# Hybrid block on eight cores: attention values' product in three fp32r terms, FP4 codes rounded by an addition on ScalarE, reordered instruction streams

### Which function is being tuned?

```python
def attn_a(x, W_spin, b_spin, W_global, W_J, beta):
    s = einsum('bni,oi->bno', x, W_spin) + b_spin
    global_influence = einsum('bmd,od->bmo', mean(s, axis=1), W_global)
    energy_fields = einsum('bnd,od->bno', s, W_J)
    affinities = softmax(einsum('bnd,bmd->bnm', energy_fields, s) / sqrt(256), axis=-1)
    local_field = einsum('bnm,bmd->bnd', affinities, s)
    return tanh(beta * (s + global_influence + local_field))

def fp4_quant_dequant(x):                 # blocks of 16, E2M1 grid
    scale = maximum(max(abs(xb), axis=-1) / 6.0, 1e-12)
    xn = xb / scale
    q = GRID[searchsorted(MID, abs(xn))] * sign(xn) * scale

def ffn(x, w_gate, w_up, w_down):         # fp4_linear quantises both operands
    return fp4_linear(silu(fp4_linear(x, w_gate)) * fp4_linear(x, w_up), w_down)

def attn_b(x, A_log, B, C, D, W_delta, b_delta):
    delta = softplus(x @ W_delta.T + b_delta).mean(-1)
    h_t = exp(delta_t * -exp(A_log)) * h_(t-1) + delta_t * (x_t @ B.T)
    y = h @ C.T + D * x

x = x + attn_a(layernorm(x)); x = x + ffn(layernorm(x))
x = x + attn_b(layernorm(x)); x = x + ffn(layernorm(x))
```

### Which lines change?

- The attention values' product is taken in three fp32r terms. ScalarE writes the high halves of the probabilities and of the values; VectorE subtracts them from PSUM and writes the low halves. ScalarE still writes the fp32 values as well, for the sum on GpSimd.
- The FP4 code is written as a 32-bit integer by an Identity activation with a bias of 1.5 * 2^29, an fp32 value at which the addition rounds to multiples of 64. GpSimd reads the lower half of each integer as bf16. All shifts of VectorE and their semaphores are gone, and so are the 16-bit weight buffers.
- For the two down-projection weight groups, the small product that fills the padding now comes before the large one, which waits for it.
- Two buffers of the state-space layer share memory with buffers of attention.
- Two activation-table loads stand at the head of ScalarE's stream, and the step that takes exp of `A_log` stands ahead of the first weight code. The streams of all engines but the DMA queue are in a new order.

```diff
@@ -30,8 +31,8 @@
 UP_Q = 2.0 ** 80
 
 
-TO_CODE = (1.0 + 2.0 ** -16) / 64.0
-CODE_SHIFT = 6
+TO_CODE = 1.0 + 2.0 ** -16
+ROUND_64 = 1.5 * 2.0 ** 29
...
@@ -136,23 +137,24 @@
         sumT = sb("sumT", [P, C])
         stok, gi, sg = sb("stok", [P, T, D]), sb("gi", [P, D]), sb("sg", [P, T, D])
         nmax, rsum, rinv = sb("nmax", [P, T]), sb("rsum", [P, T]), sb("rinv", [P, T])
-        prob, probT = sb("prob", [P, 2, N]), sb("probT", [P, 2, T, P])
+        prob, probT_hi, probT_lo = sb("prob", [P, 2, N]), sb("probT_hi", [P, 2, T, P], F32R), sb("probT_lo", [P, 2, T, P], F32R)
+        stok_hi, stok_lo = sb("stok_hi", [P, T, D], F32R), sb("stok_lo", [P, T, D], F32R)
 
 
         xn, xq = sb("xn", [P, DEPTH, D]), sb("xq", [P, DEPTH, D])
-        xk = sb("xk", [P, DEPTH, D], U16)
...
@@ -217,6 +220,9 @@
 
         def upper(ap):
             return ap.bitcast(U16).rearrange("p (n h) -> p n h", h=2)[:, :, 1]
+
+        def code_of(ap):
+            return ap.bitcast(BF16).rearrange("p (n h) -> p n h", h=2)[:, :, 0]
 
         def w_size(k):
...
-                pool.wait_ge(w_shift_done, k + 1)
+                pool.wait_ge(w_code_done, k + 1)
                 pool.wait_ge(w_scale_done, k + 1)
-                last = nc.gpsimd.tensor_tensor(blocks(wst[k][:, 0:n]), blocks(wk[k][:, 0:n].bitcast(BF16)),
-                                               per_block(wscale[:, k, 0:nb], nb), ALU.mult)
                 if k >= N_GU:
 
-                    last = twice(wst[k], wk[k], wscale[:, k])
-                last.then_inc(w_q_done, 1)
+                    twice(wst[k], wst[k], wscale[:, k]).then_inc(w_twice_done, 1)
+                    pool.wait_ge(w_twice_done, k - N_GU + 1)
+                nc.gpsimd.tensor_tensor(blocks(wst[k][:, 0:n]), blocks(code_of(wst[k][:, 0:n])),
+                                        per_block(wscale[:, k, 0:nb], nb), ALU.mult).then_inc(w_q_done, 1)
 
             def f_y(i):
...
@@ -545,6 +552,8 @@
                 bank = (G[2], DN)[k]
                 nc.scalar.activation(stok[:, 2 * k:2 * k + 2], bank.rearrange("p (t d) -> p t d", d=D),
                                      ACT.Copy).then_inc(a_stok_done, 1)
+                nc.scalar.activation(stok_hi[:, 2 * k:2 * k + 2], bank.rearrange("p (t d) -> p t d", d=D),
+                                     ACT.Copy).then_inc(a_stok_high, 1)
 
             def a_gi():
                 act.wait_ge(a_gi_ready, 1)
@@ -563,7 +572,7 @@
                 act.wait_ge(a_probT_ready, t + 1)
                 if t >= 2:
                     act.wait_ge(a_av_ready, t - 1)
-                nc.scalar.activation(probT[:, t % 2], H[t % 2].rearrange("p (m n) -> p m n", n=P),
+                nc.scalar.activation(probT_hi[:, t % 2], H[t % 2].rearrange("p (m n) -> p m n", n=P),
                                      ACT.Copy).then_inc(a_probT_done, 1)
 
             def a_tanh(t):
...
@@ -579,7 +588,10 @@
             def w_code(k):
                 n = w_size(k)
                 act.wait_ge(w_y_done, k + 1)
-                nc.scalar.activation(wk[k][:, 0:n], upper(wst[k][:, 0:n]), ACT.Copy, scale=TO_CODE).then_inc(w_code_done, 1)
+                if k == 0:
+                    act.wait_ge(const_set, 3)
+                nc.scalar.activation(wst[k][:, 0:n].bitcast(I32), upper(wst[k][:, 0:n]), ACT.Identity, bias=round_c[:],
+                                     scale=TO_CODE).then_inc(w_code_done, 1)
 
             def w_copy(i):
                 whole, high, _ = w_at(i)
@@ -590,7 +602,8 @@
                 act.wait_ge(x_y_done, n + 1)
                 if n >= DEPTH:
                     act.wait_ge(x_q_done, n - DEPTH + 1)
-                nc.scalar.activation(xk[:, n % DEPTH], upper(xn[:, n % DEPTH]), ACT.Copy, scale=TO_CODE).then_inc(x_code_done, 1)
+                nc.scalar.activation(xk[:, n % DEPTH], upper(xn[:, n % DEPTH]), ACT.Identity, bias=round_c[:],
+                                     scale=TO_CODE).then_inc(x_code_done, 1)
 
...
@@ -663,48 +677,48 @@
                 nc.scalar.activation(dA[:, t], S[0][0:NS, P:2 * P], ACT.Exp, scale=1.0 / D).then_inc(s_dA_done, 1)
 
 
+            load_exp_tanh()
+            load_exp_ln()
             a_norm(0)
             a_lnT(0)
             a_norm(2)
             a_lnT(1)
-            load_exp_ln()
             a_sT(0)
             a_sT(1)
+            s_expA()
             w_code(0)
             a_eT(0)
             a_stok(0)
+            a_eT(1)
             w_code(1)
-            a_eT(1)
+            a_stok(1)
+            w_copy(0)
             a_exp(0)
-            w_copy(0)
+            w_copy(1)
             a_gi()
             w_code(2)
+            a_probT(0)
             w_code(3)
-            w_copy(1)
-            a_stok(1)
-            s_expA()
-            a_probT(0)
+            w_code(4)
+            w_copy(2)
             a_exp(1)
-            w_copy(2)
-            w_code(4)
-            a_tanh(0)
             w_copy(3)
             a_exp(2)
+            a_tanh(0)
+            w_copy(4)
             a_probT(1)
-            w_copy(4)
+            a_exp(3)
+            a_probT(2)
+            x_norm(0)
             w_copy(5)
...
@@ -834,9 +848,6 @@
                 n = T + t
                 dve.wait_ge(x_code_done, n - DEPTH + 1)
                 normalise(normX, n, t, xn[:, n % DEPTH])
-
-            def shift(ap):
-                return nc.vector.tensor_scalar(ap, ap, CODE_SHIFT, None, ALU.logical_shift_left)
 
             def bias(norm, g, w):
 
...
@@ -878,10 +889,6 @@
                 nc.vector.scalar_tensor_tensor(at, at, DOWN_V, per_block(winv[:, k, 0:nb], nb), ALU.mult,
                                                ALU.mult).then_inc(w_y_done, 1)
 
-            def w_shift(k):
-                dve.wait_ge(w_code_done, k + 1)
-                shift(wk[k][:, 0:w_size(k)]).then_inc(w_shift_done, 1)
-
             def a_stats(t):
                 dve.wait_ge(x_loaded[t // 2], 16)
                 stats(normA, t, t)
...
@@ -895,6 +902,19 @@
             def a_nmax(t):
                 dve.wait_ge(a_score_ready, t + 1)
                 nc.vector.tensor_reduce(nmax[:, t:t + 1], S[t % 2], AX_X, ALU.max, negate=True).then_inc(a_nmax_done, 1)
+
+            def a_stok_rest(k):
+                dve.wait_ge(a_stok_high, k + 1)
+                bank, at = (G[2], DN)[k], slice(2 * k, 2 * k + 2)
+                nc.vector.tensor_tensor(stok_lo[:, at], bank.rearrange("p (t d) -> p t d", d=D), stok_hi[:, at].bitcast(F32),
+                                        ALU.subtract).then_inc(a_stok_low, 1)
+
+            def a_prob_rest(t):
+                dve.wait_ge(a_probT_done, t + 1)
+                if t >= 2:
+                    dve.wait_ge(a_av_ready, t - 1)
+                nc.vector.tensor_tensor(probT_lo[:, t % 2], H[t % 2].rearrange("p (m n) -> p m n", n=P),
+                                        probT_hi[:, t % 2].bitcast(F32), ALU.subtract).then_inc(a_prob_low, 1)
 
             def a_rinv(t):
                 dve.wait_ge(a_exp_done, t + 1)
...
@@ -1014,11 +1030,6 @@
                 s = n % DEPTH
                 dve.wait_ge(f_s1_done, k + 1)
                 nc.vector.reciprocal(hinv[:, s, at], hs1[:, s, at]).then_inc(f_inv_done, 1)
-
-            def f_shift(i):
-                n, part = divmod(i, 2)
-                dve.wait_ge(f_code_done, i + 1)
-                shift(hk[:, n % DEPTH, PARTS[part]]).then_inc(f_shift_done, 1)
 
             def f_add(n):
                 t = n % T
...
@@ -1081,136 +1092,127 @@
             a_bias(1)
             w_max(0)
             w_s1(0)
+            w_max(1)
             w_inv(0)
+            w_s1(1)
             w_y(0)
-            w_max(1)
+            w_inv(1)
             w_max(2)
-            w_s1(1)
             w_s1(2)
-            w_inv(1)
-            w_shift(0)
             w_y(1)
             w_max(3)
             w_max(4)
+            w_inv(2)
             w_s1(3)
-            w_shift(1)
             w_s1(4)
-            w_inv(2)
+            w_y(2)
             w_inv(3)
+            a_nmax(0)
+            a_stok_rest(0)
             w_inv(4)
-            a_nmax(0)
-            w_y(2)
             w_y(3)
             w_y(4)
-            w_shift(2)
             w_lo(0)
+            w_lo(1)
+            a_stok_rest(1)
+            a_prob_rest(0)
             a_nmax(1)
-            w_lo(1)
+            a_nmax(2)
+            w_lo(2)
             a_rinv(0)
-            w_lo(2)
-            w_shift(3)
-            w_shift(4)
+            a_mix(0)
...
@@ -1406,19 +1394,22 @@
                 if t == 0:
                     pe.wait_ge(a_gi_done, 1)
                 elif t >= 2:
-                    pe.wait_ge(a_probT_done, t - 1)
+                    pe.wait_ge(a_prob_low, t - 1)
                 for m in range(T):
                     last = nc.tensor.transpose(H[t % 2][:, m * P:(m + 1) * P], prob[:, t % 2, m * P:(m + 1) * P], ident[:])
                 last.then_inc(a_probT_ready, 1)
 
             def a_av(t):
```

(180 more changed lines are left out.)

133 lines of the change are left out of this document (51 added, 82 removed).

### Where does the old version spend its time?

One profiled execution on the slowest core, in us unless ns is written; L12 is line 12 of the kernel. 1 busy time (PEld: TensorE's weight loads), 2 busy tenths in 40 slices (PEclk: granted clock), 3 DMA queues, 4 the chain that ended last, 5 costly groups with the idle time before them and its releaser, 6 DMA issues.

```text
span 111.7 us, 1906 instructions; the slowest of 8 cores (111.3 to 111.7 us)
## 1 busy us (share of the span) xinstructions
PE 103.3 (92%) x552; PEld 80.3 (72%) x552; DVE 90.1 (81%) x278; ACT 66.0 (59%) x159; POOL 61.4 (55%) x101
## 2 busy tenths in 40 slices
PE   6997799999999599999999999997799999999990
PEld 2346587655768387788988977873467887899990
DVE  0348999956997799996999995889699999998641
ACT  4025948499597559684554289727468374684410
POOL 4060037509890343357369899876622459998600
PEclk9999999999999999999999999999999999999999
DMA  1899991000000000000000000000000000000112
GB/s 49 254 245 277 304 319 46 0 0 0 9 0 0 3 0 0 0 0 6 0 0 3 0 0 0 6 3 0 0 0 0 0 0 0 9 0 3 47 47 94
DMA packets 2458, 4.81 MB, mean 43 GB/s; under 512 B 400, under 2 KB 912, under 8 KB 2448
## 3 DMA queue, kind: packets, MB, share of 16 engines
q1 hardware_dynamic: 2448, 4.70, 13.6%
HBM read 4.17 MB, written 0.52 MB: 42 GB/s over the span
## 4 chain that ended last, share of the span: by engine, by line
PE 67%; ACT 11%; DVE 9%; POOL 4%; DMA 4%; issue 3%; DVEq 0%; POOLq 0%
PE gu_ps L1481 27%; PE dn_ps L1519 9%; PE dn_ps L1421 5%; PE h_ps L1499 4%; PE side_ps L1519 4%; DMA X<-in_x_dram 4%; PE side_ps L1358 3%; PE side_ps L1401 3%; ACT L497 2%; ACT sT L535 1%; ACT wk L582 1%; PE h_ps L1411 1%; POOL xq L368 1%; PE gu_ps L1433 1%; ACT lnT L527 1%
## 5 line engine op out<-in xcount | busy, mean ns | idle before, releaser
L1481 PE MATMUL gu_ps<-wgu_hi,xT_hi 128*128 128x512 f32 (+1 forms) x48 | 15.5, 403 | 0.5 <-DVE xT_lo L974 0.5
L341 POOL TENSOR_TENSOR wst<-wk,wscale 128x1024 f32<-128x1024 bf16 (+2 forms) x5 | 9.1, 1811 | 12.5 <-DVE wk L839 12.5
L353 POOL TENSOR_TENSOR h<-h,hinv 128x512 f32<-128x512 f32 (+1 forms) x16 | 12.3, 789 | 4.7 <-DVE hinv L1016 4.7
L379 POOL TENSOR_TENSOR hq<-hk,hs 128x512 f32<-128x512 bf16 (+1 forms) x16 | 12.6, 798 | 3.3 <-DVE hk L839 3.3
L1481 PE MATMUL gu_ps<-wgu_hi,xT_lo 128*128 128x512 f32 (+1 forms) x48 | 14.1, 376 | 0.0
L1481 PE MATMUL gu_ps<-wgu_lo,xT_hi 128*128 128x512 f32 (+1 forms) x48 | 14.1, 375 | 0.0
L610 ACT ACTIVATE silu<-gu_ps 128x256 f32<-128x256 f32 (+1 forms) x24 | 8.7, 365 | 6.8 <-PE gu_ps L1481 6.7
L368 POOL TENSOR_TENSOR xq<-xk,xs 128x256 f32<-128x256 bf16 x8 | 5.0, 622 | 11.7 <-DVE xk L839 11.7
L1519 PE MATMUL dn_ps<-wd_hi,hT_hi 128*128 128x256 f32 x36 | 10.6, 295 | 0.2 <-DVE hT_lo L981 0.2
L626 ACT ACTIVATE hT_hi<-h_ps 128x512 fp32r<-128x512 f32 (+1 forms) x16 | 7.5, 486 | 4.9 <-PE h_ps L1499 4.9
L1481 PEld LDWEIGHTS gu_ps<-wgu_hi,xT_lo 128*128 128x128 f32 x48 | 8.9, 188 | 1.5
(11 more groups left out here) (161 smaller groups left out, 269.7 us busy)
## 6 DMA issues: line engine op xcount, KB each, us to landing
wst<-in_w_gate_up_dram SPq DMA_DIRECT2D x2, 512.0 KB, 7.3
wst<-in_w_down_dram SPq DMA_DIRECT2D x2, 352.0 KB, 10.0
X<-in_x_dram SPq DMA_DIRECT2D x2, 256.0 KB, 4.0
out_dram<-X SPq DMA_DIRECT2D x4, 128.0 KB, 1.8
params<-in_small_dram SPq DMA_DIRECT2D x1, 400.0 KB, 10.7
wst<-in_w_gate_up_dram SPq DMA_DIRECT2D x1, 384.0 KB, 9.2
wdlT<-in_w_delta_t_dram SPq DMA_DIRECT2D x1, 272.0 KB, 10.4
wspT<-in_w_spin_t_dram SPq DMA_DIRECT2D x1, 256.0 KB, 4.6
```

The costliest lines, as they stand in the source:

```text
L341: last = nc.gpsimd.tensor_tensor(blocks(wst[k][:, 0:n]), blocks(wk[k][:, 0:n].bitcast(BF16)), per_block(wscale[:, k, 0:nb], nb), ALU.mult)
L353: nc.gpsimd.tensor_tensor(blocks(h[:, s, at]), blocks(h[:, s, at]), per_block(hinv[:, s, b0:b1], b1 - b0), ALU.mult).then_inc(f_y_done, 1)
L379: last = nc.gpsimd.tensor_tensor(blocks(hq[:, s, at]), blocks(hk[:, s, at].bitcast(BF16)), per_block(hs1[:, s, b0:b1], b1 - b0), ALU.mult)
L1481: last = nc.tensor.matmul(gu_ps[:, to], left[:, n % DEPTH, c], right[:, c, to], start=(k == 0 and c == 0), stop=(k == 2 and c == C - 1))
```

### How long did it take before?

| what | before |
|---|---|
| median of 3 runs | 113.79 us (113.75 to 113.87) |
| profiled execution, its own time | 113.47 us |
| span of the profiled execution, slowest core | 111.7 us |
| span of all 8 cores | 111.3 to 111.7 us |
| PE busy | 103.3 us (92%) |
| PEld (weight load) busy | 80.3 us (72%) |
| DVE busy | 90.1 us (81%) |
| ACT busy | 66.0 us (59%) |
| POOL busy | 61.4 us (55%) |
| granted TensorE clock | 1.0 on every core |
| chain of waits by engine | PE 67%, ACT 11%, DVE 9%, POOL 4%, DMA 4%, issue 3% |

### What was predicted before the run?

TensorE was taken to pace the FFNs, so gains had to come from attention and the state-space stage. Terms of -1.2, -0.9, -1.3, +1.2 and -0.8 us sum to -3.0 us: 110.8 us, range 108.8 to 113.0.

### Did it help?

Change in run time: +4.4%.

| | before | changed |
|---|---|---|
| median time | 113.83 us (113.75 to 113.94, 4 runs) | 118.79 us (118.03 to 119.29, 4 runs) |
| ratio | | 1.0435, 95% interval 1.0381 to 1.0488 |
| profiled execution, its own time | 113.47 us | 119.13 us |
| spans of the eight cores | 111.3 to 111.7 us | 111.1 to 117.2 us |
| DVE / ACT busy, slowest core | 90.1 / 66.0 us | 92.4 / 70.5 us |

The change made the kernel slower by 4.4%. The cores no longer agree: in the profiled execution two of them are as fast as before, one is 2 us slower and five are 4 to 6 us slower; in another execution, of 118.45 us, core 7 alone ended late, at 116.7 us.

The account below looks back on a forecast made before the run.

Parts of the forecast that it names:

- The step of the forecast that failed first: Weights beside attention: five shifts removed from VectorE give back about 2 us, at 0.3 to 0.4 us each.
- net charge of 1.2 us for a fuller VectorE: Attention: 4.1 us of subtractions less about 2 us of shifts, with values' second copy and low-half latency: +1.2 us.
- The way named for a slower kernel: Attention: low halves make VectorE the limit, all 4.1 us appear, codes run slower: 114.5 us; chance of slower 0.09.
- The table loads: Two on the chain: first to the stream's head, -1.2 us; second ahead of the first weight code, -0.9 us.
- The values' product: Attention on TensorE: a tile takes 1.36 us in place of 1.80, three of four on the chain: -1.3 us.
- The gain behind attention: State-space stage and second FFN's head: codes lose a shift (0.30 us or less) and a hop, about three count: -0.8 us.

### Why was the prediction wrong?

**The outcome.** A gain of 3 us to 110.8 us was forecast; the kernel went from 113.83 to 118.79 us, 4.4% slower. The main cause is a collision of VectorE and GpSimd in the weights' part that the removed shifts had kept away, and the fall of TensorE's clock behind it. With nothing changed but two waits, which let GpSimd's first two weight products begin only behind the scale steps, the changed kernel took 113.58 us, against 113.75 us for the kernel before on the same chip.

**The collision.** A VectorE tensor_scalar on SBUF data that starts 0.05 us after a GpSimd product stands still until that product ends: 1.93 us for a step of 0.19 us on five of eight cores, and again 1.36 us. (The step is one of the small ones that turn the block maxima of the weights into scales.) A sixth core was held once, later and for 1.93 us. This is the rule of the Trainium skill, "SBUF — State Buffer", section "Who interferes with whom": the two engines share one pair of ports, and an instruction that needs the pair and comes second waits for the whole of the first. The traces agree: 16.31 + 1.94 = 18.25 us is the end of GpSimd's product, and the scale step ends at 18.29 us. Before, a shift on VectorE stood between the code and GpSimd's product, behind the scale steps in VectorE's own stream. It looked like pure cost, 0.3 to 0.4 us each, and it was also what kept the two apart. With the shift gone, the product starts as soon as ScalarE has written the code. Where the first weights came late (VectorE waited 1.5 to 2.4 us for them), GpSimd was first by 0.05 us; where VectorE waited 0.8 to 1.1 us, ScalarE was still busy with other steps, the code came later and the scale step was first by 0.18 to 0.52 us. The kernel before was itself near a collision: its last scale step was 0.07 us ahead of GpSimd's second product. The time of the kernel is that of its slowest core, so one held core out of eight is enough. The hold needs nothing else of the change: the kernel before, with only the scale step of the third group moved into GpSimd's first product, had that step at 1.92 us on all eight cores and took 116.03 us against 114.08 us on the same chip.

**The clock.** The hold delays the first score maximum by 3.4 us on the slowest core, and TensorE stood idle for 3.2 to 3.9 us on the five held cores. Behind the gap it was granted 0.50 (1.2 GHz) for 3 to 7 us, and a score product took 3.62 us in place of 1.88. The Trainium skill, "TensorE: Matmul & The Clock Gate", section "HAM oscillation — how this bites in real kernels", says that a TensorE that stands idle between bursts of products is throttled again and starts the next burst at the low clock; the traces of these five cores agree. The core that was held once, with an idle time of 1.58 us, kept its clock and ended at 113.2 us. With the gap filled by products of a constant, held cores kept 1.00 in two executions of three; in the one with a profile they ended at 114.4 to 114.6 us in place of 115.4 to 117.2 us. So the hold itself is worth about 3 us, and the lower clock 1 to 3 us more.

**The step of the forecast that failed first** was to treat the removed shifts only as time on VectorE (about 2 us given back) and as latency, with a net charge of 1.2 us for a fuller VectorE. That they also kept VectorE and GpSimd apart was put at nothing; with the lower clock that followed it cost 5 us. The way named for a slower kernel, a VectorE so full of low halves that all their 4.1 us show and slower codes, was not what happened either: with the collision gone, the same added work costs nothing that can be seen in the total. Even so the forecast would have missed: with the two waits the change gained 0.2 us or nothing, and not 3.

**The table loads** were put at 1.2 and 0.9 us, since both lie on the chain of waits. The first was worth nearly nothing, because it ended just as its products did. ScalarE of core 0, before:

```profile
9.98 0.60 ACT L527 ACTIVATE lnT<-side_ps 128x512 f32<-128x512 f32 x1 [1.17 <-PE side_ps L1352]
10.60 1.28 ACT L497 ACT_TABLE_LOAD   x1
11.89 0.69 ACT L535 ACTIVATE sT<-h_ps,params 128x512 f32<-128x512 f32 x1
```

and with the load moved away and the two waits added:

```profile
9.64 0.60 ACT L534 ACTIVATE lnT<-side_ps 128x512 f32<-128x512 f32 x1 [1.17 <-PE side_ps L1340]
11.53 0.69 ACT L542 ACTIVATE sT<-h_ps,params 128x512 f32<-128x512 f32 x1 [1.29 <-PE h_ps L1346]
```

The copy of the first spin rows (line 535, then 542) starts 1.91 us after the last copy before it in the one and 1.89 us in the other; without the load ScalarE waits 1.29 us for TensorE. Counted from each core's first normalisation on ScalarE, this copy came 0.16 us earlier than in the kernel before (mean of eight cores), where 1.2 us had been counted. The second load stood between the first score maximum and its exponential, and it is gone from there. Core 0 of the kernel before:

```profile
20.80 1.28 ACT L497 ACT_TABLE_LOAD   x1 [2.36 <-DVE nmax L897]
22.09 0.69 ACT L559 ACTIVATE prob<-side_ps,nmax 128x512 f32<-128x512 f32 x1
```

and of the changed kernel with the two waits:

```profile
21.26 0.68 ACT L568 ACTIVATE prob<-side_ps,nmax 128x512 f32<-128x512 f32 x1
```

Over the eight cores of these two executions the maximum comes 0.2 us later on average (20.50 against 20.27 us), and the exponential 1.0 us earlier (21.21 against 22.23 us). So the count of 0.9 us for this load was about right. It does not show on every core: VectorE now takes the second weight group ahead of finishing the first, and where the weights come late it waits for them. In the profile of the same kernel on another chip, core 0 had the maximum at 21.02 us in place of 20.15, and the exponential at 21.69 us, only 0.4 us earlier:

```profile
11.97 1.22 DVE L868 TENSOR_REDUCE wmax<-wst 128x64 f32<-128x1024 f32 x1 [0.92 <-DMA wst<-in_w_gate_up_dram]
...
21.02 0.63 DVE L904 TENSOR_REDUCE nmax<-side_ps 128x1 f32<-128x512 f32 x1
```

**The values' product** was nearly right: on the chain of the slowest core two tiles took 1.45 us and two 1.68 to 1.70, where 1.36 had been worked out (1.80 to 1.99 us before), and three terms against plain fp32 gave 0.3 us in the total and about 0.5 us at the first silu, where 0.1 us net had been forecast.

**The gain behind attention** (0.8 us for shorter code steps) was not there at the end, and the new order lost what attention had gained. With the collision removed the kernel led the kernel before by 1.6 us at the first silu (42.48 against 44.09 us, mean of eight cores), by 1.0 us at the first silu of the second FFN (83.55 against 84.58 us) and by 0.4 us at the end of the same execution; over all executions the mean spans were 111.26 and 111.48 us. With the old order behind attention, and everything else of the change, the lead was 1.7, 2.1 and 1.8 us at these three points, and the kernel took 112.49 us, 1.1% less than the kernel before (0.9860 to 0.9925). So the stages behind attention added 0.4 us to the lead until the second FFN, and 0.1 us of it was left at the end. In the new order the sum over the rectified values of the third state-space tile stands behind the copy of the fourth tile, and on core 0 the decay started 2.3 us later; that this step is the main part of the loss is not tested alone. That the new streams would themselves cost something was not in the sum at all. The best form of this change that was measured gains 1.3 us, less than half of the 3.0 us of the forecast.

### What carries over to other kernels?

Before an operation is taken out, look at what it orders: if engine A's step was the last thing that engine B waited for, B will now start against another part of A's stream, and with VectorE and GpSimd both on SBUF who starts first decides over microseconds. Two items that end at the same time both carry the blame on a chain of waits; before a piece of it is counted as a saving, look at what else ends where it ends. Look at all cores of a profile first: spans of 111.1 and 117.2 us with the same work in one execution say that a race, and not a cost, is to be sought.

### What did the runs show of the hardware?

- The hold goes both ways. On core 1 of the changed kernel a scale step of 0.19 us took 1.93 us behind GpSimd's product. On core 0 of the changed kernel GpSimd's product, begun 0.17 us behind VectorE's product with the reciprocal scales (line 889, 16.13 to 17.35 us), is recorded with 2.84 us; it took 1.94 us on core 1, where it began first (16.31 us). VectorE's block maxima are not held: two of them over 704 numbers took 1.67 us together beside GpSimd's product on core 0 (from 17.26 us) and also 1.67 us on core 1 (from 19.44 us), where GpSimd stood idle until 20.78 us.
- The signs were in the trace of before: GpSimd's weight product is recorded there with 2.84 and 1.93 us for the same shape, and the normalisation of the state-space layer with 1.22 us on one tile and 0.41 us on another (that this one is the same hold was not tested). A mean per group (632 ns) hides this; the single instructions show it.
- The clock did not fall at once: on core 6 of the changed kernel TensorE was idle from 23 to 27 us, the grant was still 1.00 from 27 to 28 us and 0.50 from 28 us on, when it was working again. With a scale step moved into GpSimd's product in the kernel before, the clock fell to 0.50 behind an idle time of 2.43 us on one core and stayed at 1.00 behind 1.77 to 2.00 us on three.
- ScalarE's code as an addition with a bias tile and a 32-bit result took 719 ns for 128x512 in place of 628 ns, and 512 ns for 128x256 in place of 413 ns. GpSimd's product from 16-bit halves of 32-bit words took 1062 ns, as from packed 16-bit codes (1061 ns).
